# A gated cross-attention block: where TensorE does the other stages' products within a place of the loop

## The chip, the cores and the metric

One core of a Trainium2 chip runs the whole kernel in one launch. The metric is the device time of that core in microseconds (us). Three runs of the kernel before took 4387.34 to 4391.15 us, with a median of 4389.28.

## The reference

x is (128 sequences, 128 tokens, 256), ctx the same shape. Four blocks follow each other, each adding to x:

```python
x = x + tanh(g_xattn[0]) * L0_xattn(layernorm(x), ctx, ctx, mask)   # 16 heads of 16, q = x, k = v = ctx
x = x + tanh(g_ffn[0])   * L0_ffn(layernorm(x), ...)                # 8 experts of 64, the best one counts
x = x + tanh(g_xattn[1]) * L1_xattn(layernorm(x), ctx, key_mask, q_w, q_b, k_w, k_b, v_w, v_b)
x = x + tanh(g_ffn[1])   * L1_ffn(layernorm(x), ...)                # shared SwiGLU of 512, and 2 of 8 experts of 256
```

An attention is `softmax(mask(q k^T / 4)) v` for each of 16 heads. Softmax needs the maximum of each row of the scores.

## The kernel before, in words

A group is 4 sequences (512 tokens); there are 32 groups. `run_turn(i, ...)` is written once for each engine, and every engine goes through the same 32 **places** (`p` in `range(SLOTS)`) of a turn. In one turn the first attention is done for group i + 1 and the second one for group i, along with what lies between them. Turns -2, -1, 0, 30, 31 and 32 are written out with parts left out; turns 1 to 29 are a hardware loop. Behind the loop comes the expert part (L1067 and after), which the change doesn't touch. The order of work is written out by hand: each engine does its instructions strictly as the text says, and semaphores make it wait.

An attention of a group is 16 **units** of work (a sequence and 4 heads each), one for each place: places 0 to 15 start the units of the first attention, places 16 to 31 those of the second. A unit goes through these steps, on the engines named, the lags in places:

- place p, TensorE `scores` (L781, L786): scores of unit p in bank SQ. VectorE `maxima` (L1412): the negated maximum of each row. `scores` of p + 1 waits for it.
- at even places, TensorE `turn_maxima` (L797): turns the maxima of the two units before into bank OB; VectorE `copy_maxima` (L1417) copies them to mT. At places 2, 6, 10, ... `turn_maxima` first waits for `divide` (L1395 to L1400) to have read OB.
- place p + 3, TensorE `scores_turned` (L809, L813, L816): the scores of the unit with keys on the partitions, less the maxima in mT, in one of two banks. Here they are called the turned scores. The mask matmul L809 is there in the first attention alone.
- place p + 4, ScalarE `exponentials` (L1152, L1154); place p + 5, POOL `low_probabilities` (L644).
- place p + 6, TensorE `values` (L837): 12 small matmuls into bank OB. At even places it waits for `copy_maxima` of the same place, as both use OB.

Between these steps TensorE does the products of the other stages, at fixed places: keys (p 1, 2), the second half of the first expert block (3, 4), values of the second attention (5, 6), a count (7), transpositions of normalised rows (8, 9, 15, 17, 25) and of the context (19, 21), queries (10), logits (11, 27), `shared_first` (12, 13, 14, 16, 17, 19, 21, 22) and `shared_second` (17 to 20, 22 to 24, 26) of the shared SwiGLU, the tokens' transposition (29) and `ffn0_first` (27, 28, 29, 31). Places 0 and 30 have none. VectorE's part of a place stands in this order: `divide`, `maxima`, at even places `copy_maxima`, and then what the other stages need: e.g. `ffn0_split` (L1431, L1433, p 1 and 2), `measure_two` (p 5, 6), `turned_low` (L1352, p 9, 10, 26), `gate_rows` (p 12, 13, 17, 20), `swiglu_product` (L1440, L1444), `low` (L1352: of the context as CT_l at p 20 and 22), `top1_rows` (L1472 to L1479, p 28), which makes the tokens. POOL's `inverse_std` and ScalarE's `normalise` (L1168) stand behind `measure_one` and `measure_two`. The product of a shared stage goes on to ScalarE (L1188) and POOL (L657), which also scatters rows in places 17 to 24 (L665).

Of the kernel before, what the change touches and what calls it, by code (L numbers as in the profile page):

```python
# [34 lines left out]
ST_LAG, EXP_LAG, LOW_LAG, AV_LAG = 3, 4, 5, 6  # L35
# [64 lines left out]
def build(nc, a, out):  # L100
# [11 lines left out]
    with ExitStack() as ctx:  # L112
# [628 lines left out]
        def _(pe):  # L741
# [3 lines left out]
            at = W_COLS["W1"][0]  # L745
# [44 lines left out]
            def turn_maxima(l, g, u, whole):  # L790

                k = u // 2
                pe.wait_ge(max_done[l].sem, max_done[l].at(g, u))
                if whole:
                    l_, g_, s_ = whole
                    pe.wait_ge(o_read[l_].sem, o_read[l_].at(g_, s_))
                pe.transpose(maxT, negmax[:, k % 2, :], idb[:, :]).then_inc(t_ready[l].by(k), 1)  # L797

            def scores_turned(l, g, v, two_before):
                s, j = divmod(v, 4)  # L800
                tok = slice(s * P, (s + 1) * P)
                bank = ST[v % 2]
                k = v // 2
                pe.wait_ge(mt_ready[l].sem, mt_ready[l].at(g, k))
                if two_before:
                    l_, g_, v_ = two_before
                    pe.wait_ge(exp_done[l_].sem, exp_done[l_].at(g_, (v_, 1)))
                if l == 0:
                    pe.matmul(ps[:, bank, :].rearrange("p (n q) -> p n q", n=4), maskb[:, s, :],  # L809
                              idb[:, :].unsqueeze(1).to_broadcast([P, 4, P]), start=True, stop=False,  # L810
                              skip_group_check=True)
                for c in range(4):
                    pe.matmul(by_heads(bank)[:, c // 2, c % 2, :], pick[:, 4 * (v % 2) + c, :], mT[:, k % 2, :],  # L813
                              start=(l == 1 and c == 0), stop=False, skip_group_check=True)
                for t in range(KT):
                    mm = pe.matmul(by_heads(bank)[:, t, :, :], KS[l][:, j, t, tok], QS[l][:, j, :, t, tok],  # L816
                                   start=False, stop=True, skip_group_check=True)
                mm.then_inc(st_ready[l].by(v), 1)
# [96 lines left out]
            def push_others(n):  # L915

                pe.matmul(ps[:, F0[n], :], expert_of[:, 2 * n:2 * n + 2, :].rearrange("r e h -> r (e h)"),
                          tokT[:, :], start=False, stop=True, skip_group_check=True).then_inc(e_g1.by(n), 1)
# [41 lines left out]
            def run_turn(i, l0, l1, pre, f1):  # L960
                def at(p):
                    return unit(i, p, l0, l1, f1)

                def whole_before(p):

                    done = at(p - AV_LAG)
                    return (done[0], done[1], done[2] // 4) if done and done[2] % 4 == 3 else None

                for p in range(SLOTS):
                    if at(p):  # L970
                        scores(*at(p), at(p - 1))
                    if at(p - ST_LAG):
                        scores_turned(*at(p - ST_LAG), at(p - ST_LAG - 2))
                    if p % 2 == 0 and at(p - 1):
                        turn_maxima(*at(p - 1), whole_before(p - 1))
                    if l1:
                        if p in (1, 2):

                            pe.wait_ge(e_act.sem, e_act.at(i, p))
                            keys(i, p - 1)  # L980
                        if p in (3, 4):
                            ffn0_second(i, 2 * p - 6)
                            ffn0_second(i, 2 * p - 5)
                        if p in (5, 6):
                            pe.wait_ge(lo["k"].sem, lo["k"].at(i, p - 5))
                            kept_values(i, p - 5)
                        if p == 7:
                            pe.wait_ge(resid["b"].sem, resid["b"].at(i, SEQS - 1))
                            count_keys(i)
                        if p == 8:  # L990
                            pe.wait_ge(lo["v1"].sem, lo["v1"].at(i, 1))
                            turn(i, "c", xn, (T, T + 1))
                        if p == 10:
                            queries(i, 0)
                            queries(i, 1)
                    if f1:
                        if p == 9:
                            if l1:
                                pe.wait_ge(nan_made.sem, nan_made.at(i, 0))
                            turn(i - 1, "d", xd, F)  # L1000
                    if f1 and p == 11:
                        logits(i - 1, "d", "router_w", XD, F[1])
                    if f1:
                        if p == 13 and l1:
                            pe.wait_ge(lo["qc"].sem, lo["qc"].at(i, KT - 1))
                        if p in SHARED_AT:
                            shared_first(i - 1, SHARED_AT.index(p))
                        if p == 15:
                            ranks(i - 1)
                        if p in SECOND_AT:  # L1010
                            shared_second(i - 1, SECOND_AT.index(p))
                    if pre:
                        if p == 15:
                            if l1:
                                pe.wait_ge(lo["qc"].sem, lo["qc"].at(i, KT - 1))
                            turn(i + 2, "a", xn, (T, T), [0])
                        if p == 17:
                            pe.wait_ge(lo["qa"].sem, lo["qa"].at(i + 2, 0))
                            turn(i + 2, "a", xn, (T, T), [1])
                        if p == 19:  # L1020
                            pe.wait_ge(lo["qa"].sem, lo["qa"].at(i + 2, 1))
                            turn_context(i + 2, 0)
                        if p == 21:
                            pe.wait_ge(lo["ct"].sem, lo["ct"].at(i + 2, 0))
                            turn_context(i + 2, 1)
                    if l0:
                        if p == 25:
                            if pre:
                                pe.wait_ge(lo["ct"].sem, lo["ct"].at(i + 2, 1))
                            elif l1:  # L1030
                                pe.wait_ge(lo["qc"].sem, lo["qc"].at(i, KT - 1))
                            if f1:
                                pe.wait_ge(prod.sem, prod.at(i - 1, STEPS - 1))
                            turn(i + 1, "b", xn, (T, T + 1))
                        if p == 27:
                            logits(i + 1, "b", "Wg", XT, T + 1)
                            ffn0_first(i + 1, 1)
                        if p == 28:
                            if f1:
                                pe.wait_ge(summed.sem, summed.at(i - 1, 1))  # L1040
                            elif l1:
                                pe.wait_ge(nan_made.sem, nan_made.at(i, 0))
                            ffn0_first(i + 1, 0)
                        if p == 29:
                            turn_tokens(i + 1)
                            ffn0_first(i + 1, 3)
                        if p == 31:
                            pe.wait_ge(tokT_ready.sem, tokT_ready.at(i + 1, 0))
                            push_others(0)
                            push_others(1)  # L1050
                            ffn0_first(i + 1, 2)
                            push_others(2)
                            push_others(3)
                    if at(p - AV_LAG):
                        l, g, v = at(p - AV_LAG)
                        turned_here = at(p - 1) if p % 2 == 0 else None
                        if v >= 4:
                            values(l, g, v, (l, g, v // 4 - 1), turned_here)
                        elif l == 0:
                            values(l, g, v, (1, i - 1, SEQS - 1) if f1 else None, turned_here)  # L1060
                        else:
                            values(l, g, v, (0, i + 1, SEQS - 1) if l0 else None, turned_here)

            turns(run_turn, pe.Fori)


# [710 lines left out]
```

## Time and profile before

| | us |
|---|---|
| median of 3 runs | 4389.28 |
| the profiled execution | 4385.97 |
| its span | 4384.2 |
| TensorE busy | 3504.7 (80%) |
| VectorE busy | 2874.9 (66%) |
| POOL busy | 2657.5 (61%) |
| ScalarE busy | 2401.0 (55%) |

Times of the trace count from the start of the span. PE is TensorE, PEld its weight loads, DVE VectorE, ACT ScalarE, POOL GpSimd. A row of a timeline gives start, duration, engine, line, operation, what is written and read, and in brackets the idle time of the engine just before it with what ended it. Matmuls overlap: the duration of one is longer than the distance to the next. A row of the windows gives the stretch, its length, the busy time (and instructions) of PE, PEld, DVE, ACT and POOL, the granted clock PEclk, the DMA share and GB/s. PEclk 1.00 is the full TensorE clock of 2.4 GHz, 0.50 is 1.2 GHz.

### The profile page before, as it was taken

How to read it: one execution, taken by the hardware profiler on the slowest of the kernel's cores; microseconds unless marked ns; L12 is line 12 of the kernel's file. 1: busy time of each engine (PE TensorE's matmuls, PEld its weight loads, DVE VectorE, ACT ScalarE, POOL GpSimd, SP SyncE). 2: the span in 40 equal slices, each digit the busy share in tenths (PEclk: the TensorE clock that was granted, in tenths of full speed). 3: DMA queues.
4: the chain of work that ended last, by engine and by line, in shares of the span. 5: the costliest groups of instructions: out<-in, count | busy, mean ns of one | idle time of the engine just before them, and what ended most of it. 6: DMA issues, size and time to landing. Idle time of an engine off the chain costs nothing. (4 is left out here: it accounts for less than half of the span.)

```text
span 4384.2 us, 116488 instructions
## 1 busy us (share of the span) xinstructions
PE 3504.7 (80%) x40080; PEld 2574.5 (59%) x40081; DVE 2874.9 (66%) x8102; ACT 2401.0 (55%) x4289; POOL 2657.5 (61%) x3097
## 2 busy tenths in 40 slices
PE   3898989989899898888989898889898659998000
PEld 2566666666666666666666666666666447776000
DVE  5677777777777777777766777767776555554333
ACT  3666666666666666666666666666665435554000
POOL 5466666666666666666666666665665455554776
PEclk9899999999999999999999999999999779999555
DMA  3333333333333333333333333333322334444666
GB/s 101 102 87 92 93 87 87 87 87 87 92 91 91 89 88 91 92 92 90 94 96 88 87 92 93 91 87 87 87 75 58 99 107 145 147 146 144 203 201 191
DMA packets 290302, 453.74 MB, mean 103 GB/s; under 512 B 39910, under 2 KB 164604, under 8 KB 289532
## 3 DMA queue, kind: packets, MB, share of 16 engines
q1 hardware_dynamic: 251388, 341.79, 28.3%
q0 software_dynamic: 38400, 104.91, 8.2%
q8 instruction: 346, 5.67, 0.6%
q14 instruction: 168, 1.38, 0.1%
HBM read 253.62 MB, written 174.06 MB: 98 GB/s over the span
## 5 line engine op out<-in xcount | busy, mean ns | idle before, releaser
L644 POOL TENSOR_TENSOR prob<-prob 128x512 f16<-128x512 f32 x1024 | 1207.4, 1188 | 172.8 <-ACT prob L1154 170.3
L1412 DVE TENSOR_REDUCE negmax<-ps 128x4 bf16<-128x512 f32 x1024 | 700.3, 684 | 630.6 <-PE ps L786 626.0
L1152 ACT ACTIVATE prob<-ps,lnP 128x512 f32<-128x512 f32 x1024 | 700.9, 684 | 233.0 <-PE ps L816 232.1
L1154 ACT ACTIVATE prob<-ps,lnP 128x512 f16<-128x512 f32 x1024 | 704.9, 688 | 0.0
L837 PE MATMUL ps<-V_h,prob 128*128 128x17 f16 x8192 | 468.8, 172 | 39.1 <-DVE mT L1417 30.9
L837 PEld LDWEIGHTS ps<-V_h,prob 128*128 128x128 f16 x8192 | 417.7, 97 | 107.6 <-issue 37.5
L786 PE MATMUL ps<-key_stack,query_stack 128*128 128x128 f16 x4096 | 410.1, 224 | 18.3 <-DMA query_stack<-queries_laid_out 11.8
L813 PE MATMUL ps<-mT,pick 128*128 128x128 bf16 x4096 | 411.3, 225 | 16.3 <-ACT prob L1154 15.7
L837 PE MATMUL ps<-V_l,prob 128*128 128x17 f16 x4096 | 409.0, 171 | 0.0
L816 PE MATMUL ps<-query_stack,key_stack 128*128 128x256 f16 x2048 | 405.6, 281 | 0.0
L722 POOL DMA_INDIRECT x_after_a<-slot_rows,ridx x272 | 258.1, 949 | 227.7 <-PE ps L1073 180.4
L652 POOL TENSOR_TENSOR x_after_c<-att,x_after_b 128x256 f32<-128x256 f32 x128 | 92.7, 724 | 486.8 <-DVE att L1400 486.8
L657 POOL TENSOR_TENSOR hid<-hid 128x256 f16<-128x256 f32 x256 | 175.8, 687 | 305.4 <-ACT hid L1188 302.1
L813 PEld LDWEIGHTS ps<-mT,pick 128*128 128x128 bf16 x4096 | 301.7, 101 | 88.1 <-ACT prob L1154 23.1
L837 PEld LDWEIGHTS ps<-V_l,prob 128*128 128x128 f16 x4096 | 337.7, 97 | 23.3 <-issue 0.3
L786 PEld LDWEIGHTS ps<-key_stack,query_stack 128*128 128x128 f16 x4096 | 285.0, 99 | 87.9 <-issue 22.8
L1188 ACT ACTIVATE hid<-hid 128x256 f16<-128x256 f32 x256 | 107.0, 418 | 375.1 <-DVE hid L1444 375.1
L734 POOL DMA_INDIRECT key_stack<-ydram,yidx x256 | 246.7, 964 | 99.7 <-issue 83.2
L847 PE MATMUL ps<-XD_h,WH 128*128 128x256 f16 x1024 | 295.2, 288 | 2.2 <-DVE hid L1444 2.1
L847 PE MATMUL ps<-XD_l,WH 128*128 128x256 f16 x1024 | 294.6, 288 | 0.0
L847 PE MATMUL ps<-XD_h,WL 128*128 128x256 f16 x1024 | 294.5, 288 | 0.0
L665 POOL DMA_INDIRECT slot_rows<-xd,slot_i x256 | 257.6, 1006 | 45.2 <-issue 44.3
(282 smaller groups left out, 9275.8 us busy)
## 6 DMA issues: line engine op xcount, KB each, us to landing
query_stack<-queries_laid_out SPq DMA_DIRECT2D x384, 128.0 KB, 4.0
key_stack<-keys_laid_out SPq DMA_DIRECT2D x192, 256.0 KB, 3.8
ydram<-x_ln SPq DMA_DIRECT2D x136, 256.0 KB, 2.1
x_ln<-in_x SPq DMA_DIRECT2D x32, 512.0 KB, 4.0
ctx_in<-in_ctx SPq DMA_DIRECT2D x32, 512.0 KB, 3.8
queries_laid_out<-Q_h SPq DMA_DIRECT2D x64, 256.0 KB, 2.1
queries_laid_out<-Q_l SPq DMA_DIRECT2D x64, 256.0 KB, 2.4
x_in<-in_x SPq DMA_DIRECT2D x32, 512.0 KB, 5.5
```

The source lines that it names most:

```text
L644: pool.tensor_tensor(PL[:, v % 4, :], P32[:, v % 4, :], PH[:, v % 4, :], ALU.subtract)\
L665: pool.indirect_dma_start(slot_rows[:, :], bass.IndirectOffsetOnAxis(slot_i[:, c:c + 1], 0), xd[:, s, :].bitcast(I32), None).then_inc(scat ...
L722: pool.indirect_dma_start(r_in[i % 2][:, h_, :].bitcast(I32), None, slot_rows[:, :], bass.IndirectOffsetOnAxis(ridx[:, h_, i:i + 1], 0))\
L734: pool.indirect_dma_start(c_y[i % 2][:, c, :], None, ydram[:, :], bass.IndirectOffsetOnAxis(yidx[:, n:n + 1], 0))\
L786: mm = pe.matmul(by_heads(SQ)[:, t, e, :], QS[l][:, j, e, t, tok], KS[l][:, j, t, tok], start=(l == 1 and t == 0 and e == 0), stop=True, s ...
L813: pe.matmul(by_heads(bank)[:, c // 2, c % 2, :], pick[:, 4 * (v % 2) + c, :], mT[:, k % 2, :], start=(l == 1 and c == 0), stop=False, skip ...
L816: mm = pe.matmul(by_heads(bank)[:, t, :, :], KS[l][:, j, t, tok], QS[l][:, j, :, t, tok], start=False, stop=True, skip_group_check=True)
L837: mm = pe.matmul(O[:, h, :], (PH, PL)[pp][:, v % 4, c * P:(c + 1) * P], V[l][pv][:, s * HEADS + h, :], start=(j == 0 and c == 0 and n == 0 ...
L847: mm = pe.matmul(out_, w(pw, name, k, m * P, P), src[px][:, k, tok], start=(start and n == 0), stop=(stop and bias is None and n == 3 * KT ...
L1152: act.activation(P32[:, v % 4, :], src, ACT.Exp, bias=lnP[:, :], scale=scale)\
L1154: act.activation(PH[:, v % 4, :], src, ACT.Exp, bias=lnP[:, :], scale=scale)\
L1412: dve.tensor_reduce(negmax[:, k % 2, 4 * r:4 * r + 4], ps[:, SQ, :].rearrange("p (c k) -> p c k", c=4), AX, ALU.max, negate=True).then_inc ...
```

## The change

In `run_turn` of TensorE the calls of `scores_turned` and `turn_maxima` move from ahead of all products of the other stages to behind them, and stand just ahead of `values`. Nothing is added or removed, and the texts of the other engines are the same.

```diff
                 for p in range(SLOTS):
                     if at(p):
                         scores(*at(p), at(p - 1))
-                    if at(p - ST_LAG):
-                        scores_turned(*at(p - ST_LAG), at(p - ST_LAG - 2))
-                    if p % 2 == 0 and at(p - 1):
-                        turn_maxima(*at(p - 1), whole_before(p - 1))
                     if l1:
                         if p in (1, 2):
...
                             push_others(2)
                             push_others(3)
+                    if at(p - ST_LAG):
+                        scores_turned(*at(p - ST_LAG), at(p - ST_LAG - 2))
+                    if p % 2 == 0 and at(p - 1):
+                        turn_maxima(*at(p - 1), whole_before(p - 1))
                     if at(p - AV_LAG):
```

TensorE's instructions of place 8 of the loop, from the scores to the first matmul of the values, before (in brackets the semaphores that a row waits for):

```order
L781 MATMUL ps<-mask_bias,idb 128x512 [waits max_done0]
L786 MATMUL ps<-key_stack,query_stack 128x128 x4
L807 REGISTER_ALU [waits mt_ready0]
L809 MATMUL ps<-idb,mask_bias 128x512 [waits exp_done0]
L813 MATMUL ps<-mT,pick 128x128 x4
L816 MATMUL ps<-query_stack,key_stack 128x256 x2
L797 MATMUL ps<-idb,negmax 8x128 [waits max_done0]
L759 MATMUL ps<-id,xn 128x128 [waits xn_ready_c,low_v1]
L759 MATMUL ps<-id,xn 128x128 [waits xn_ready_c] x3
L759 MATMUL ps<-id,xn 128x128 x4
L824 REGISTER_ALU
L837 MATMUL ps<-V_h,prob 128x17 [waits plo_done0,mt_ready0]
```

And the same place of the changed kernel:

```order
L781 MATMUL ps<-mask_bias,idb 128x512 [waits max_done0]
L786 MATMUL ps<-key_stack,query_stack 128x128 x4
L759 MATMUL ps<-id,xn 128x128 [waits xn_ready_c,low_v1]
L759 MATMUL ps<-id,xn 128x128 [waits xn_ready_c] x3
L759 MATMUL ps<-id,xn 128x128 x4
L807 REGISTER_ALU [waits mt_ready0]
L809 MATMUL ps<-idb,mask_bias 128x512 [waits exp_done0]
L813 MATMUL ps<-mT,pick 128x128 x4
L816 MATMUL ps<-query_stack,key_stack 128x256 x2
L797 MATMUL ps<-idb,negmax 8x128 [waits max_done0]
L824 REGISTER_ALU
L837 MATMUL ps<-V_h,prob 128x17 [waits plo_done0,mt_ready0]
```

The eight transpositions of the normalised rows went ahead of L809 to L797, and L797 now stands next to the L837 that waits for mt_ready, the copy that L797 enables.

TensorE at place 29 before, where the tokens of group i + 1 are turned (L909) and `ffn0_first` follows (L847):

```order
L786 MATMUL ps<-key_stack,query_stack 128x128 [waits max_done1]
L786 MATMUL ps<-key_stack,query_stack 128x128 x3
L807 REGISTER_ALU [waits mt_ready1]
L813 MATMUL ps<-mT,pick 128x128 [waits exp_done1]
L813 MATMUL ps<-mT,pick 128x128 x3
L816 MATMUL ps<-query_stack,key_stack 128x256 x2
L909 MATMUL ps<-id,tokens 128x128 [waits tok_ready]
L909 MATMUL ps<-id,tokens 128x128 x3
```

And in the changed kernel:

```order
L786 MATMUL ps<-key_stack,query_stack 128x128 [waits max_done1]
L786 MATMUL ps<-key_stack,query_stack 128x128 x3
L909 MATMUL ps<-id,tokens 128x128 [waits tok_ready]
L909 MATMUL ps<-id,tokens 128x128 x3
L847 MATMUL ps<-XT_h,WH 128x512
```

The wait for the tokens moved ahead of the turned scores, which now stand behind six L847 matmuls.

## Rows read from the trace of the kernel before

**Rows 1.** The page: span, and busy time by engine

```profile
span 4384.2 us, 116488 instructions
PE 3504.7 (80%) x40080; PEld 2574.5 (59%) x40081; DVE 2874.9 (66%) x8102; ACT 2401.0 (55%) x4289; POOL 2657.5 (61%) x3097
```

**Rows 2.** Line L903: count, durations, first and last start

```profile
L903 PE MATMUL ps<-key,ones x32: 167/168/178, 146.1 to 3394.4; 128*128 128x4 f16 x32
```

**Rows 3.** Windows: stages of places 2, 6, 20 and 28; the turn; behind place 25

```profile
2119.59:2121.31 1.72, 1.72 (x8) 0.60 (x8) 1.69 (x4) 0.24 (x1) 1.72 (x2) 1.00 0.02 5
2135.22:2137.16 1.94, 1.94 (x15) 1.19 (x15) 1.79 (x6) 0.62 (x2) 1.71 (x2) 1.00 0.03 10
2177.51:2178.17 0.66, 0.66 (x7) 0.59 (x7) 0.66 (x3) 0.66 (x2) 0.63 (x2) 1.00 0.33 74
2205.26:2206.57 1.31, 1.31 (x8) 0.60 (x8) 1.23 (x16) 1.22 (x2) 0.00 (x0) 1.00 0.86 290
2112.11:2217.91 105.80, 94.02 (x1134) 68.77 (x1134) 75.79 (x229) 66.72 (x122) 66.15 (x79) 0.95 0.33 90
2194.98:2202.30 7.32, 7.19 (x65) 5.39 (x66) 3.46 (x9) 6.78 (x12) 5.72 (x7) 0.53 0.22 71
```

**Rows 4.** Waits of TensorE from 1000 to 3000: total, times, longest

```profile
PE ps L797 <- DVE att L1400: 26.9, 82, 0.5
...
PE ps L837 <- DVE mT L1417: 15.2, 38, 0.4
```

**Rows 5.** Timeline of TensorE, places 0 and 4

```profile
2113.09 0.22 PE L797 MATMUL ps<-idb,negmax 128*8 128x128 bf16 x1
2113.70 0.19 PE L837 MATMUL ps<-V_h,prob 128*128 128x17 f16 x1 [0.39 <-DVE mT L1417]
...
2127.41 0.22 PE L797 MATMUL ps<-idb,negmax 128*8 128x128 bf16 x1
2127.56 0.28 PE L930 MATMUL ps<-WH,hid 128*128 128x256 f16 x1
```

**Rows 6.** Timelines of VectorE and TensorE, places 2 to 4 and 6 to 8

```profile
2119.90 0.20 DVE L1417 COPY mT<-ps 8x128 bf16<-8x128 bf16 x1
...
2126.21 0.39 PE L781 MATMUL ps<-mask_bias,idb 128*128 128x512 bf16 x1
...
2135.53 0.20 DVE L1417 COPY mT<-ps 8x128 bf16<-8x128 bf16 x1
...
2139.03 0.39 PE L781 MATMUL ps<-mask_bias,idb 128*128 128x512 bf16 x1
```

**Rows 7.** Line L1433: durations least/median/most in ns

```profile
L1433 DVE SCALAR_TENSOR_TENSOR hid<-hid x128: 691/693/1667, 127.4 to 3381.7; 128x512 f16<-128x512 f32 x128
```

**Rows 8.** Timeline of TensorE, the transpositions of place 8

```profile
2141.89 0.77 PE L759 MATMUL ps<-id,xn 128*128 128x128 f32 x5 [0.16 <-ACT xn L1168]
```

**Rows 9.** Timelines of TensorE and VectorE, place 10

```profile
2147.11 0.39 PE L809 MATMUL ps<-idb,mask_bias 128*128 128x512 bf16 x1 [0.60 <-ACT prob L1154]
...
2148.26 1.27 DVE L1352 SCALAR_TENSOR_TENSOR XD_l<-ps,XD_h 128x512 f16<-128x512 f32 x2
```

**Rows 10.** Timelines of VectorE and TensorE, places 12 to 14

```profile
2155.34 0.20 DVE L1417 COPY mT<-ps 8x128 bf16<-8x128 bf16 x1
...
2159.85 0.42 DVE L1444 SCALAR_TENSOR_TENSOR hid<-hid,ps 128x256 f32<-128x256 f32 x1
...
2160.95 0.22 PE L797 MATMUL ps<-idb,negmax 128*8 128x128 bf16 x1 [0.24 <-DVE att L1400]
```

**Rows 11.** Timeline of TensorE, place 21

```profile
2182.12 0.66 PE L766 MATMUL ps<-id,ctx_in 128*128 128x128 f32 x4 [1.50 <-DVE CT_l L1352]
```

**Rows 12.** Timeline of TensorE, place 25

```profile
2194.98 2.71 PE L759 MATMUL ps<-id,xn 128*128 128x128 f32 x8 [3.72 <-ACT xn L1168]
```

**Rows 13.** Timelines of VectorE and TensorE, places 28 and 29

```profile
2207.43 0.17 DVE L1479 TENSOR_SCALAR tokens<-oh 128x32 f16<-128x32 f32 x1
...
2207.66 0.40 PE L909 MATMUL ps<-id,tokens 128*128 128x128 f16 x4
```

## The prediction

> **What bounds the kernel now.** The page comes first: a span of 4384.2 us, TensorE the busiest engine with 3504.7 us [rows 1]. The program's loop covers the first 3.54 ms of it; the expert part behind is the same text before and after. The groups by line give the length of one turn: the one matmul of L903 runs once a turn, 32 times, from 146.1 to 3394.4, so a turn takes 3248.3 / 31 = 104.8 us [rows 2]. I take the turn from 2112.11 to 2217.91, 105.8 us long, as the pattern, with TensorE busy for 94.02 of it [rows 3]. The waits of 1000 to 3000 (19 turns) say that TensorE waits little for these: for the copy of the maxima 38 times, 15.2 us in all, so twice a turn for 0.40; for the divisions 82 times, 26.9 us [rows 4]. So in the loop TensorE is the bound, and its order is nearly closed: nearly every place starts when the place before ends. The change adds no work and no DMA, passes no queue of SP or POOL, and moves no instruction of another engine. It must therefore be priced by what TensorE waits for in the new order, and by what the others then get late.
>
> Below, D is how far TensorE is behind the old timetable at the start of a place, within one turn. A stage of W us now runs ahead of the turned scores and the turning of the maxima (T, L797).
>
> **The return.** values() of an even place waits for the copy of the maxima (L1417) that T has just enabled, since both use bank OB. At place 0, which has no stage, values start 0.61 after T, 0.39 of it idle; at place 4 the stage starts 0.15 after T and hides the copy [rows 5]. In the new order nothing stands between. The even places 2 to 28 all have a stage: 14 places, each 0.61 - 0.15 = 0.46 longer. Cover: none is left. 14 x 0.46 = 6.4.
>
> **What is given back.** T waits for a division at places 2, 14 and 22 (0.24 at place 14 [rows 10]; I count 0.2 and 0.3 for its sisters, around the mean of 26.9 / 82 [rows 4]), and the turned scores of place 10 wait 0.60 for an exponential [rows 9]. A stage ahead covers these. Alone, the return and this give 6.4 - 1.4 = 5.0 a turn.
>
> **What gets late on VectorE.** The copy stands in VectorE's queue ahead of the rest of its place; this rest, and the maxima of the next place behind it, now start W later. Step by step:
> - Places 2 and 3. The copy starts at 2119.90; VectorE then works without a gap until the maxima of place 3 end, and place 4 starts at 2126.21, just behind [rows 6]. T comes W = 1.72 later [rows 3] less its division and a VectorE lag of 0.4 there, so the copy is 1.3 late and place 4 too: D = 1.3. Place 4 adds its return: 1.8.
> - Places 6 and 7, the same pattern: copy at 2135.53, place 8 at 2139.03 [rows 6], W = 1.94 [rows 3], 0.3 absorbed: D = 1.8 + 1.6 = 3.4.
> - Place 8. The transpositions wait for ScalarE's rows already [rows 8], whose chain starts at measure_two behind the same copy: 3.4 late too. What stood ahead of that wait (turned scores 0.66, three passes of 512 columns at 0.22; T and its 0.70 to the values) now stands behind: + 1.36, D = 4.8. Place 9 loses its two short waits: 4.5. Place 10: + 0.46 - 0.60, so 4.3.
> - Place 11. XD_l takes 1.27 behind the copy [rows 9], the logits now ask for it at once: + 0.4. Place 12: + 0.46. D = 5.15.
> - Place 14. shared_first(2) waits for the product that ends at 2160.27, which is 4.93 behind the copy of 2155.34 [rows 10]. The copy moves by D + 1.3; so the product is ready at 2166.2. The stage asks for it directly behind the scores, at 2160.95 - 0.24 - 0.82 + 5.2 = 2165.1 (0.82 are the turned scores and T's start): a new wait of 1.1. With return and division D = 6.5. Places 16, 18: 7.45.
> - Places 20 and 21. TensorE waits 1.50 for CT_l at 2182.12 [rows 11], and VectorE makes it behind the copy of place 20, which moves by D + 0.66 [rows 3] = 8.1. The wait ends 8.1 later, and the turned scores (0.44 here, without mask) stand behind: D = 8.55.
> - Place 25. TensorE waits 3.72 for ScalarE's rows [rows 12]. Their chain runs over POOL from the product of place 20, also 8.1 late. The returns of places 22 and 24 drown in this wait. The turned scores follow at the low clock, 0.8: D = 8.9.
> - Places 26, 27: return 0.46, and XT_l 0.4 late: 9.75.
> - Places 28, 29. The tokens are ready at 2207.60 (row at 2207.43) and TensorE turns them at 2207.66, with no slack [rows 13]. They are made behind the copy of place 28, which now waits for W = 1.31 [rows 3]; this wait ends 9.75 + 1.31 = 11.06 later and 0.44 of turned scores stand behind it: D = 11.5. Places 30 and 31 add nothing; ScalarE's exponential of place 0 gets 2.2 later, but its Gelus still end ahead of VectorE's need.
>
> **Sum.** 11.5 us a turn. 29 loop turns and four partial ones outside the loop, together about 31 turns: + 356. The profiled execution took 4385.97 (span 4384.2), so 4742; the median of the runs shown, 4389.28, is 3.3 above it: **4745**.
>
> **A rule against one term.** TensorE's place 4 hangs on VectorE's splits of place 2, which L1433 shows at 691 ns least and up to 1667 [rows 7]. The Trainium skill (SBUF — State Buffer, Who interferes with whom) says that a VectorE instruction with two SBUF inputs and a GpSimd instruction that reads SBUF exclude each other for the whole instruction. By that rule the splits, started 1.3 later, could fall behind POOL's run and lose up to 1 us each; the sum would be 10.2 a turn, 4705. The long and short durations agree with it; I keep 11.5.
>
> **Rivals.**
> - *Only the return.* If VectorE has more slack than the pattern turn shows, D is 5.0 a turn: 4389 + 155 = 4544. For it: VectorE is idle 30 of 105.8 us [rows 3]. Against: places 4, 8 and 29 start within 0.1 of VectorE's last word.
> - *The clock falls oftener.* After the 3.72 wait the mean granted clock is 0.53 over 7.32 us [rows 3], the level of 1.2 GHz; that spell costs about 3.4. The new waits at places 7 to 9 and 14 may bring a second and a third of half that length: 5 a turn more, + 160, 4905. Against: after the 1.50 wait of place 21 it stayed at 2.4 GHz. The Trainium skill (TensorE: Matmul & The Clock Gate, What's actually happening) has the low clock as the default, which activity releases; the trace agrees in its two levels.
> - *Faster.* Stages done earlier by 0.66 to 0.88 feed ScalarE, VectorE and POOL earlier; if the chain behind place 20 started by its tanh and not by the copy, the waits of 3.72 and 1.50, the low clock behind them (3.4) and the 1.4 above could go: 10.0 against 6.4, so - 3.6 a turn, 4389 - 112 = 4277. It decides by whether VectorE's copy of place 20 comes before its product. In the queue it does, so I hardly believe it.
> - *Nothing measurable.* Return and gains cancel: needs 5.0 of further gain from the same chain.
>
> **Chances.** Forecast 0.62; clock 0.18; only the return 0.15; faster 0.03; same 0.02. About 0.2% (9 us) is what a measurement of this kernel can tell from no change. The range leaves out the return alone and what lies below (0.20): its low end, 4590, is 6.5 a turn, the return and half of VectorE's part without places 3 and 14; its high end, 4920, takes in the clock rival.
>
> **What would show it.** Right: waits of L837 for L1417 sixteen times a turn instead of twice; new waits of L847 for the product at place 14, of L909 for L1479; longer waits of L759 for L1168; divisions no longer ahead of L797; a turn of some 116 to 117. The step on VectorE is wrong if the returns are there but the turn is 110. All is wrong if L837 shows no new wait.

## The result and the profile after

The changed kernel takes 4743.79 us (median of four runs, 4729.6 to 4752.36) against 4389.6: a ratio of 1.0804, 95% interval 1.0773 to 1.0835. 4745 was forecast. The end came out; several terms of the sum did not, and they made up for each other, so part of the agreement is luck. The page of the kernel after answers to [rows 1]:

```profile
span 4750.6 us, 116488 instructions
PE 3598.7 (76%) x40080; PEld 2624.8 (55%) x40081; DVE 2838.6 (60%) x8102; ACT 2422.7 (51%) x4289; POOL 2646.8 (56%) x3097
PEclk9899999999999999999999999999999869999555
```

As many instructions as before; VectorE and POOL are even a little less busy. TensorE is busy for 94 us more, at the same work: part of it ran at a lower clock (below). The once-a-turn matmul of L903, answering to [rows 2]:

```profile
L903 PE MATMUL ps<-key,ones x32: 177/178/178, 146.2 to 3759.3; 128*128 128x4 f16 x32
```

So a turn takes 3613.1 / 31 = 116.55 us instead of 104.78: + 11.77, where 11.5 was forecast, and 31 x 11.77 = 365 is the difference of the spans (366). The profiled execution is the slowest of the four; by the medians it is 354 / 31 = 11.4. These figures include the partial turns. The whole turns of the loop between 1000 and 3000 last 105.8 us in the mean before and 117.3 after, 11.5 more. What TensorE waits for from 1000 to 3000, now 17.2 turns instead of 19.1, answers to [rows 4] (total, times, longest):

```profile
PE ps L837 <- DVE mT L1417: 94.9, 272, 0.5
PE ps L759 <- ACT xn L1168: 79.3, 57, 3.6
...
PE ps L781 <- issue: 54.6, 17, 3.5
...
PE ps L766 <- DVE CT_l L1352: 36.8, 17, 2.5
...
PE ps L909 <- DVE tokens L1479: 22.5, 17, 1.3
...
PE ps L781 <- DVE negmax L1412: 17.8, 17, 1.1
...
PE ps L884 <- DVE XT_l L1352: 8.4, 17, 0.5
PE ps L797 <- DVE att L1400: 8.4, 17, 0.5
PE ps L847 <- DVE hid L1444: 7.0, 17, 0.4
PE ps L884 <- DVE XD_l L1352: 4.8, 17, 0.3
```

and in the kernel before, the rows of the same view that were not shown:

```profile
PE ps L759 <- ACT xn L1168: 54.5, 67, 3.7
PE ps L781 <- issue: 47.9, 19, 2.9
PE ps L766 <- DVE CT_l L1352: 29.8, 19, 2.0
...
PE ps L809 <- ACT prob L1154: 11.3, 19, 0.6
PE ps L813 <- ACT prob L1154: 6.9, 27, 0.6
```

Each total divided by its number of turns (17.16 and 19.09) and subtracted gives this account of a turn:

| us a turn | before | after | change |
|---|---|---|---|
| return of the copy (L837 for L1417) | 0.80 | 5.53 | + 4.73 |
| normalised rows (L759 for L1168) | 2.85 | 4.62 | + 1.77 |
| tokens (L909) | 0 | 1.31 | + 1.31 |
| XT_l, XD_l, product (L884, L847) | 0 | 1.18 | + 1.18 |
| maxima (L781 for L1412) | 0 | 1.04 | + 1.04 |
| head of the loop (L781, issue) | 2.51 | 3.18 | + 0.67 |
| CT_l (L766) | 1.56 | 2.14 | + 0.58 |
| divisions (L797 for L1400) | 1.41 | 0.49 | - 0.92 |
| exponentials (L809, L813) | 0.95 | 0 | - 0.95 |

With two smaller waits that are gone (0.63) it makes + 8.8. The other 3.0 us are not waits. They go with the clock. The mean granted clock of the whole execution is 0.897 over 4750.6 us, before it was 0.910 over 4384.2. Time lost to a lower clock is estimated as (1 - clock) x span: 489 us against 395, 94 more, or 3.0 a turn. That is also how much longer TensorE is busy. The windows show where the clock fell, in the turn from 2105.69 (second row: behind the wait of place 21; third: behind the wait for the tokens; fourth: place 25; fifth: places 8 and 9):

```profile
2105.69:2225.29 119.60, 99.56 (x1133) 71.45 (x1134) 74.94 (x229) 67.66 (x123) 65.36 (x79) 0.91 0.30 79
2185.23:2189.00 3.77, 3.77 (x28) 2.77 (x25) 1.35 (x4) 1.62 (x3) 3.42 (x5) 0.55 0.14 43
2212.60:2216.30 3.70, 3.64 (x18) 1.97 (x19) 1.79 (x3) 0.60 (x1) 0.00 (x0) 0.54 0.41 136
2198.49:2202.50 4.01, 3.84 (x31) 2.88 (x32) 0.10 (x1) 4.01 (x8) 2.54 (x3) 0.57 0.65 181
2137.30:2144.00 6.70, 6.20 (x40) 4.69 (x41) 2.34 (x7) 6.30 (x12) 3.34 (x5) 0.52 0.01 2
```

This turn is 3 us longer than the mean. The waits are the same in every whole turn to a few hundredths (place 21: 2.13 to 2.16, once 2.46), but the clock behind them isn't, and the turns last from 114.5 to 121.1 us. Of the 16 whole turns from 1047.77 to 2925.28 all have a low spell at place 8, 6 have it last through place 9, 6 have one behind the wait of place 21 and 5 one behind the wait for the tokens. In the next turn, for instance, the clock fell at place 8 but not behind place 21 nor behind the tokens:

```profile
2256.90:2260.80 3.90, 3.54 (x26) 2.31 (x27) 0.50 (x4) 3.90 (x8) 3.30 (x5) 0.56 0.00 0
2302.00:2305.80 3.80, 3.76 (x50) 3.52 (x50) 2.64 (x6) 2.90 (x6) 3.62 (x5) 1.00 0.34 78
2330.20:2334.00 3.80, 3.23 (x39) 2.18 (x39) 3.00 (x7) 2.16 (x4) 0.20 (x1) 1.00 0.42 125
```

Nor is the spell behind place 21 new. The kernel before has it in 13 of its 18 whole turns from 1054.16 to 2958.55, behind a wait of 1.50 to 2.01. The pattern turn of the prediction is one of the 5 without it, whose waits are 1.49 to 1.50. A turn with it, and then the pattern turn:

```profile
1230.69 0.66 PE L766 MATMUL ps<-id,ctx_in 128*128 128x128 f32 x4 [1.57 <-DVE CT_l L1352]
...
1230.69:1235.50 4.81, 4.44 (x40) 3.28 (x41) 3.98 (x10) 3.28 (x7) 4.49 (x5) 0.70 0.20 49
2183.30:2187.10 3.80, 3.43 (x47) 2.86 (x44) 2.92 (x9) 3.18 (x8) 3.45 (x5) 1.00 0.15 45
```

Place by place, (1 - clock) x time is about 5.5 us a whole turn before and 8.1 after. New are 2.3 at places 8 and 9 and 0.5 at place 29; behind place 21 it is 0.6 less than before, at places 25 to 28 the same, at the head of the loop 0.2 more.

Timelines of TensorE and VectorE in the turn from 2105.69, places 6 to 8, 14, 21, 25 and 29:

```profile
2131.36 0.22 PE L797 MATMUL ps<-idb,negmax 128*8 128x128 bf16 x1
2131.88 0.18 PE L837 MATMUL ps<-V_h,prob 128*128 128x17 f16 x1 [0.31 <-DVE mT L1417]
...
2131.61 0.21 DVE L1417 COPY mT<-ps 8x128 bf16<-8x128 bf16 x1 [1.48 <-PE ps L797]
...
2134.96 0.39 PE L781 MATMUL ps<-mask_bias,idb 128*128 128x512 bf16 x1 [1.05 <-DVE negmax L1412]
...
2136.45 0.73 PE L759 MATMUL ps<-id,xn 128*128 128x128 f32 x2 [0.88 <-ACT xn L1168]
...
2160.03 0.28 PE L847 MATMUL ps<-XD_h,WH 128*128 128x256 f16 x1 [0.41 <-DVE hid L1444]
...
2183.98 0.66 PE L766 MATMUL ps<-id,ctx_in 128*128 128x128 f32 x4 [2.15 <-DVE CT_l L1352]
...
2198.49 1.86 PE L759 MATMUL ps<-id,xn 128*128 128x128 f32 x4 [3.57 <-ACT xn L1168]
...
2212.66 0.29 PE L909 MATMUL ps<-id,tokens 128*128 128x128 f16 x1 [1.32 <-DVE tokens L1479]
```

The first three rows are the return: L797, VectorE idle until it and then the copy, TensorE idle until that. The rest are the waits on VectorE's late work, as the prediction named them; those of places 21 and 25 were there before, at 1.50 and 3.72 in the pattern turn.

### The profile page after: what moved, and what is told of

Its sections match the earlier page's. It is cut to its first block and busy times, and to the rows that moved or that the text cites. A ratio compares the mean times of both kernels' runs of the same rounds, so it can differ in the third digit from the quotient of the medians.

```text
span 4750.6 us, 116488 instructions
## 1 busy us (share of the span) xinstructions
PE 3598.7 (76%) x40080; PEld 2624.8 (55%) x40081; DVE 2838.6 (60%) x8102; ACT 2422.7 (51%) x4289; POOL 2646.8 (56%) x3097
## 5 line engine op out<-in xcount | busy, mean ns | idle before, releaser
L644 POOL TENSOR_TENSOR prob<-prob 128x512 f16<-128x512 f32 x1024 | 1186.9, 1169 | 367.2 <-ACT prob L1154 364.7
L1412 DVE TENSOR_REDUCE negmax<-ps 128x4 bf16<-128x512 f32 x1024 | 700.1, 684 | 402.8 <-PE ps L786 399.1
L837 PE MATMUL ps<-V_h,prob 128*128 128x17 f16 x8192 | 471.1, 172 | 183.5 <-DVE mT L1417 176.4
L837 PEld LDWEIGHTS ps<-V_h,prob 128*128 128x128 f16 x8192 | 407.7, 97 | 265.3 <-DVE mT L1417 200.1
L1417 DVE COPY mT<-ps 8x128 bf16<-8x128 bf16 x512 | 107.5, 210 | 603.6 <-PE ps L797 603.0
L813 PE MATMUL ps<-mT,pick 128*128 128x128 bf16 x4096 | 422.2, 229 | 0.0
L837 PE MATMUL ps<-V_l,prob 128*128 128x17 f16 x4096 | 409.1, 171 | 0.0
L813 PEld LDWEIGHTS ps<-mT,pick 128*128 128x128 bf16 x4096 | 328.9, 103 | 129.2 <-issue 33.7
L759 PE MATMUL ps<-id,xn 128*128 128x128 f32 x768 | 201.8, 373 | 186.3 <-ACT xn L1168 177.1
L837 PEld LDWEIGHTS ps<-V_l,prob 128*128 128x128 f16 x4096 | 338.1, 97 | 7.6
L781 PE MATMUL ps<-mask_bias,idb 128*128 128x512 bf16 x512 | 205.1, 401 | 140.3 <-issue 89.0
L847 PE MATMUL ps<-XD_h,WH 128*128 128x256 f16 x1024 | 288.9, 282 | 14.5 <-DVE hid L1444 14.4
```

The source lines that it names most:

```text
L644: pool.tensor_tensor(PL[:, v % 4, :], P32[:, v % 4, :], PH[:, v % 4, :], ALU.subtract)\
L781: pe.matmul(ps[:, SQ, :].rearrange("p (n k) -> p n k", n=4), idb[:, :], maskb[:, s:s + 1, :].to_broadcast([P, 4, P]), start=True, stop=Fal ...
L837: mm = pe.matmul(O[:, h, :], (PH, PL)[pp][:, v % 4, c * P:(c + 1) * P], V[l][pv][:, s * HEADS + h, :], start=(j == 0 and c == 0 and n == 0 ...
L847: mm = pe.matmul(out_, w(pw, name, k, m * P, P), src[px][:, k, tok], start=(start and n == 0), stop=(stop and bias is None and n == 3 * KT ...
L1412: dve.tensor_reduce(negmax[:, k % 2, 4 * r:4 * r + 4], ps[:, SQ, :].rearrange("p (c k) -> p c k", c=4), AX, ALU.max, negate=True).then_inc ...
```

## The experiments

Ratios are against the kernel before (4389 to 4390 us). "A turn" is from L903 as above, and "the clock's part" is (1 - clock) x span as above.

**Only the turned scores behind the stages.** `turn_maxima` goes back, directly behind `scores`:

```diff
                         scores(*at(p), at(p - 1))
+                    if p % 2 == 0 and at(p - 1):
+                        turn_maxima(*at(p - 1), whole_before(p - 1))
...
                     if at(p - ST_LAG):
                         scores_turned(*at(p - ST_LAG), at(p - ST_LAG - 2))
-                    if p % 2 == 0 and at(p - 1):
-                        turn_maxima(*at(p - 1), whole_before(p - 1))
```

> The changed kernel, with turn_maxima put back ahead of the stages; only the turned scores stand behind them. Theory (the cost comes with the turning of the maxima, whose copy TensorE waits for and VectorE queues its work behind): the turned scores alone cost what stands behind a wait at places 8, 21, 25 and 29 (0.66 + 0.44 + 0.8 + 0.44) less the 0.60 of place 10, so 1.8 us a turn, about 4445 us, and L837 waits for L1417 twice a turn again. Rival (late turned scores make late exponentials and values): above 4600.

4497.77 us, ratio 1.025 (1.0233 to 1.0267), a turn of 108.31: + 3.5, twice the 1.8 of the theory and far below the rival. The waits (same view as above):

```profile
PE ps L797 <- DVE att L1400: 94.6, 146, 0.9
...
PE ps L837 <- DVE mT L1417: 1.1, 5, 0.3
```

The edit did more than was meant: it also took the turned scores away from between the scores and L797, where they had covered the divisions, which now cost 94.6 / 18.5 = 5.1 us a turn, 3.7 more than before. The returns are nearly gone, those of places 0 and 30 too, where two a turn were expected. The net of + 3.5 holds both and does not price the turned scores. Losing the cover of the divisions costs waits of 3.7, losing that of the copy 4.7 (table above).

**Only the turning of the maxima behind the stages.** `scores_turned` goes back behind `scores`, `turn_maxima` stays ahead of `values`:

```diff
                         scores(*at(p), at(p - 1))
+                    if at(p - ST_LAG):
+                        scores_turned(*at(p - ST_LAG), at(p - ST_LAG - 2))
...
-                    if at(p - ST_LAG):
-                        scores_turned(*at(p - ST_LAG), at(p - ST_LAG - 2))
                     if p % 2 == 0 and at(p - 1):
                         turn_maxima(*at(p - 1), whole_before(p - 1))
```

> The changed kernel, with the turned scores put back ahead of the stages; only turn_maxima stands behind them. Theory: most of the loss stays, about 9.5 us a turn, so 4685 us, with sixteen waits of L837 for L1417 a turn. Rival (the turned scores are the cause): below 4500.

4595.37 us, ratio 1.0467 (1.0449 to 1.0484), a turn of 111.50: + 6.7, less than the 9.5 of the theory and more than the rival. The waits:

```profile
PE ps L837 <- DVE mT L1417: 92.6, 275, 0.5
...
PE ps L781 <- DVE negmax L1412: 40.3, 36, 1.2
```

The returns alone are + 4.4 a turn; the mean clock from 1000 to 3000 is 0.94 (0.95 before, 0.93 in the changed kernel). The maxima are the larger part; the turned scores are not small.

**The turned scores alone, priced anew.** The new order at odd places only, where no maxima are turned:

```diff
-                    if at(p - ST_LAG):
+                    if at(p - ST_LAG) and p % 2 == 0:
                         scores_turned(*at(p - ST_LAG), at(p - ST_LAG - 2))
...
+                    if at(p - ST_LAG) and not (p % 2 == 0):
+                        scores_turned(*at(p - ST_LAG), at(p - ST_LAG - 2))
```

> The new order at odd places alone, where no maxima are turned; the even places stand as before. It prices the turned scores by themselves. Theory: they only cost where they now stand behind a wait (0.44 at places 21 and 29, 0.8 at 25), about 1.7 us a turn, 4440 us. Rival 1 (nothing: they fill the same time on either side): 4385 to 4400. Rival 2 (late exponentials are a cause of their own): above 4500.

4490.4 us, ratio 1.0235 (1.0218 to 1.0252), a turn of 107.91: + 3.1 where 1.7 was expected. Per turn the waits for the normalised rows rise by 1.5 (80.2 / 18.5 against 2.85), the head of the loop by 0.7, CT_l by 0.6, and 0.95 for exponentials goes:

```profile
PE ps L759 <- ACT xn L1172: 80.2, 60, 4.3
PE ps L781 <- issue: 59.8, 18, 3.5
PE ps L766 <- DVE CT_l L1356: 39.7, 18, 2.5
```

That and smaller changes of the other waits make some 1.8; the clock's part grew by another 1.0 (mean clock 0.905 over 4481.2). Turned scores behind a stage have a price of their own, at the odd places about 3 us a turn. About a third of it may be place 31, which alone cost 1.1 on the kernel before (below).

**The order of the two exchanged.** Both stay behind the stages, but `turn_maxima` comes first, so that the turned scores run while VectorE copies:

```diff
-                    if at(p - ST_LAG):
-                        scores_turned(*at(p - ST_LAG), at(p - ST_LAG - 2))
                     if p % 2 == 0 and at(p - 1):
                         turn_maxima(*at(p - 1), whole_before(p - 1))
+                    if at(p - ST_LAG):
+                        scores_turned(*at(p - ST_LAG), at(p - ST_LAG - 2))
```

> The changed kernel, with turn_maxima ahead of the turned scores (both still behind the stages), so that the turned scores, 0.44 to 0.66 us, cover the return of the copy. Theory (the return is 0.37 us sixteen times a turn, and VectorE's lateness grows with every 0.44 to 0.66 that the copy comes later): the sixteen waits of L837 for L1417 go (5.5 us a turn), the waits for VectorE get shorter by about 2 us, the division of place 30 costs 0.4 more; 6.5 to 7 us a turn less, 4530 us. Rival (the copy itself is not on the path; what costs is that the turned scores are late): above 4650.

4567.77 us, ratio 1.0413 (1.0395 to 1.043), a turn of 110.71: 5.8 less than the changed kernel, where 6.5 to 7 were expected. The returns fell to 5.8 / 18.1 = 0.3 a turn:

```profile
PE ps L837 <- DVE mT L1417: 5.8, 20, 0.3
```

Half of the loss goes with the exchange of two neighbours, and everything else stays behind the stages. The return fell by 5.2 and the clock's part by 1.1 (0.900 over 4566.6). The 2 us of shorter waits for VectorE that were expected did not come. Those for the product, XT_l and XD_l fell by 0.9 together; those for divisions, maxima, CT_l and the normalised rows grew by 1.8. So this run shows the return, and that the other waits together do not shrink with a copy 0.44 to 0.66 earlier.

**A second copy.** In the changed kernel VectorE copies the turned maxima to a spare tile first:

```diff
                 dve.wait_ge(t_ready[l].sem, t_ready[l].at(g, k))
+                dve.tensor_copy(spare[0:8, :], maxT)
                 dve.tensor_copy(mT[0:8, k % 2, :], maxT).then_inc(mt_ready[l].by(k), 1)
```

> The changed kernel, with a second, idle copy of the turned maxima (to a spare tile) ahead of the one that TensorE waits for. Theory: every return and everything on VectorE behind it gets longer by one such copy, 0.14 to 0.2 us sixteen times a turn, 2.2 to 3.2 us a turn, so 4810 to 4845 us. Rival (the return is covered by something else): below 4770.

4806.46 us, ratio 1.0948 (1.0921 to 1.0974), a turn of 118.38, 1.8 more: the wait of the values went from 5.53 to 129.1 / 16.9 = 7.6 a turn. At 63 us more it lies a little below the range given. The longer return passes on to the time nearly in full.

**VectorE's copy at the end of its place.**

```diff
-                    if p % 2 == 0 and at(p - 1):
-                        l, g, u = at(p - 1)
-                        copy_maxima(l, g, u // 2)
...
                         if p == 28:
                             top1_rows(i + 1, link_b)
+                    if p % 2 == 0 and at(p - 1):
+                        l, g, u = at(p - 1)
+                        copy_maxima(l, g, u // 2)
```

> The changed kernel, with VectorE's copy of the maxima put at the end of its place, behind the work of the other stages. Theory (about half of the loss is VectorE's work queued behind the late copy): the waits of L847 for L1444, of L909 for L1479, of L781 for L1412 at place 8 and the longer one of L766 for L1352 go, the returns stay; 4540 to 4640 us, 4565 likeliest. Rival 1 (all of the loss is TensorE's own wait for the copy): no change, 4744. Rival 2 (VectorE is still busy when TensorE turns the maxima, so that the returns grow by as much): above 4700.

4867.53 us, ratio 1.1094 (1.1075 to 1.1112), a turn of 120.23: slower than the changed kernel, as the second rival said. The waits for product, tokens, maxima, XT_l and CT_l did vanish from the list, but the copy now came when VectorE was through:

```profile
PE ps L837 <- DVE mT L1417: 287.5, 265, 4.7
```

17.3 us a turn instead of 5.5. That the other waits vanished fits the theory, but does not show it: TensorE is itself held up for as much as 4.7 us at a place, and would find late work ready. What is shown is that moving the copy back only swaps several waits for a longer one.

**The old order at places 28 and 29 alone**, all others new:

```diff
-                    if at(p - ST_LAG):
+                    if at(p - ST_LAG) and p in (28, 29):
                         scores_turned(*at(p - ST_LAG), at(p - ST_LAG - 2))
-                    if p % 2 == 0 and at(p - 1):
+                    if p % 2 == 0 and at(p - 1) and p in (28, 29):
                         turn_maxima(*at(p - 1), whole_before(p - 1))
```

(and the same calls with `not (p in (28, 29))` ahead of `values`)

> The changed kernel, with the old order at places 28 and 29 alone. Theory: the wait of L909 (1.31 us a turn), the return of place 28, the turned scores behind that wait and the fall of the clock behind it go: 3 us a turn less, 4650 us. Rival (the wait is only displaced, the turn ends no earlier): 4725 or more.

4691.64 us, ratio 1.0685 (1.0667 to 1.0703), a turn of 114.67: 1.9 less than the changed kernel. The wait of L909 is gone, as forecast; the gain of 1.9 lies below the 3 expected. The waits fell by about 1.4 in all, of it 1.3 for the tokens, 0.35 for returns, and the normalised rows wait 0.2 longer (84.1 / 17.4 = 4.8 a turn). The clock's part fell by 0.3 only (0.898 over 4693.4): the spell behind the tokens was there in 5 of 16 turns.

**gate_rows behind CT_l, on the kernel before and on the changed one.** This was to test the chain named for places 21 and 25.

```diff
-                        if p == 20:
-                            gate_rows(i - 1, 3, link_d)
...
+                    if f1 and p == 20:
+                        gate_rows(i - 1, 3, link_d)
                     if l0:
                         if p == 26:
```

> The kernel before, with VectorE's gate_rows(3) of place 20 (2.9 us in the trace) put behind the product and CT_l of that place. This asks whether the chain named for places 21 and 25 is the true one: copy of place 20, gate_rows, product, CT_l and POOL. Theory: CT_l is ready 2.9 us earlier, the wait of L766 (1.57 us a turn) goes, POOL's run can start 1.6 us earlier; about 1.5 us a turn less, 4343 us. Rival (POOL or ScalarE sets the wait of place 25 by itself, and takes back what place 21 gains): 4385 to 4395.

4391.71 us, ratio 1.0004 (0.9994 to 1.0014): nothing. The wait for CT_l (1.56 a turn) is gone, but TensorE now waits 42.4 / 19.1 = 2.2 a turn for the next maxima:

```profile
PE ps L786 <- DVE negmax L1412: 42.4, 19, 3.2
```

> The same edit on the changed kernel. Theory: the wait of L766 (2.14 us a turn) goes, and with it the fall of the clock behind it (0.55 mean over 3.77 us in the turn that was read); 2 to 4 us a turn less, 4650 to 4680 us. Rival (place 25 takes it back): above 4720.

4778.82 us, ratio 1.0886 (1.0868 to 1.0904): 35 us slower than the changed kernel, with 40.1 us of the same new wait, about as long as the one for CT_l had been. The 35 us are mostly clock: its part grew by 27 us (0.892 over 4782.2, 516 against 489). Both theories fell: gate_rows still stood ahead of the maxima of place 21. What binds place 21 is then all that VectorE has between the copy of place 20 and those maxima, not CT_l for itself; the next run asks this.

**gate_rows and keep_gates at place 25**, on the kernel before:

```diff
-                        if p == 20:
-                            gate_rows(i - 1, 3, link_d)
-                        if p == 24:
+                        if p == 25:
+                            gate_rows(i - 1, 3, link_d)
                             keep_gates(i - 1, link_d)
```

> The kernel before, with VectorE's gate_rows(3) and keep_gates moved from places 20 and 24 to place 25, where VectorE is idle for 5.9 us in the turn that was read. In the first try gate_rows stood ahead of the maxima of place 21 still, and the wait only changed its name. Theory (VectorE's queue between the copy of place 20 and the maxima of place 21 sets the wait of place 21 and the start of the run of POOL to place 25): 1.5 us a turn less, 4340 us. Rival (POOL's own run sets place 25 and takes it back): 4380 to 4395.

4341.77 us, ratio 0.9895 (0.9879 to 0.9912), a turn of 103.12: 1.7 less, as the corrected theory said. No wait for CT_l nor for the maxima is left in the list; place 25 takes 1.0 back (L759 75.5 / 19.4 = 3.9 a turn against 2.85). Two calls were moved here and no run moved keep_gates alone; the wait that went is the one that gate_rows stood ahead of.

**And the turned scores between two pieces of the stage** at places 10, 14 and 22:

```diff
                             queries(i, 0)
+                            turned_part(p)
                             queries(i, 1)
...
                 wide(ps[:, HB[k % 2], 0:HALF], "sw1", j, XD, tok)
+                if between:
+                    between()
...
-                            shared_first(i - 1, SHARED_AT.index(p))
+                            shared_first(i - 1, SHARED_AT.index(p), (lambda: turned_part(p)) if p == 14 else None)
+                            if p == 22:
+                                turned_part(p)
```

(`turned_part` makes the two calls that stood ahead of the stage at these places)

> The same, and at places 10, 14 and 22 the turned scores and the maxima stand between two pieces of the stage: one piece ahead covers the wait for the exponential or the division (0.60, 0.24 and 0.37 us), the other behind covers the return. Theory: 1.2 us a turn less than without, 4305 us. Rival (what stands behind the copy on VectorE is later by the first piece and takes the gain back): no better than without.

4327.49 us (4325.89 to 4338.11), ratio 0.9868 (0.9851 to 0.9884), the fastest of these kernels. It is 14 us below the one without, where 37 were expected, and the two intervals overlap by a little, so this step is likely and not shown. The 0.6 for the exponential of place 10 is gone, but L847 now waits 0.3 at two places for VectorE: a part of the rival came too.

**The new order at place 31 alone**, on the kernel before:

```diff
-                    if at(p - ST_LAG):
+                    if at(p - ST_LAG) and p != 31:
                         scores_turned(*at(p - ST_LAG), at(p - ST_LAG - 2))
...
+                    if at(p - ST_LAG) and not (p != 31):
+                        scores_turned(*at(p - ST_LAG), at(p - ST_LAG - 2))
```

> The kernel before, with the new order at place 31 alone, the last of the turn. TensorE's idle time at the head of the loop (L781, no releaser shown) is 2.5 us a turn in every kernel with the old order there and 3.2 to 3.3 in every one with the new order, which the prediction had not foreseen. Theory (the order of place 31 sets it): 0.7 us a turn more, 4408 to 4415 us. Rival (it comes from the state of the other engines in the changed kernels, and not from this place): 4385 to 4394.

4431.34 us, ratio 1.0102 (1.0085 to 1.0119), a turn of 105.88: + 1.1. The theory holds as to the place, not as to the size: the idle time at the head of the loop went from 2.5 to 61.2 / 18.9 = 3.2, and the rows of place 25 are waited for 0.5 longer. These two are about all of the + 1.1. The prediction had counted place 31 at nothing.

## Why the prediction was right in the end, and where it was not

The mean lateness D at the start of a place, over the 16 whole turns after and the 18 before, against the forecast:

| start of place | forecast | mean | | start of place | forecast | mean |
|---|---|---|---|---|---|---|
| 4 | 1.3 | 0.4 | | 22 | 8.55 | 7.1 |
| 8 | 3.4 | 2.4 | | 26 | 8.9 | 8.4 |
| 9 | 4.8 | 4.9 | | 28 | 9.75 | 8.6 |
| 13 | 5.15 | 5.1 | | 30 | 11.5 | 10.85 |
| 15 | 6.5 | 5.8 | | end of turn | 11.5 | 11.5 |
| 20 | 7.45 | 6.1 | | | | |

- **TensorE is the bound, its order nearly closed: right.** No other engine's instruction moved and the whole difference is 31 turns of 11.8 us, 8.8 of them more waits of TensorE.
- **The return: right as a mechanism, over-priced.** Sixteen waits a turn instead of two: 272 in 17 turns. But T to values takes 0.52 and not 0.61 where VectorE is not still busy with the maxima, as it was at place 0 from which the price came. 0.52 - 0.15 = 0.37 at 14 places is 5.2, not 6.4. The exchange of the two neighbours and the second copy show that it passes on to the time.
- **What is given back: 1.4 forecast, 1.9 measured.** The short waits of L813 for exponentials went as well.
- **Places 2 to 4: missed.** D was 0.4 at place 4 where 1.3 was forecast, and 2.4 at place 8 where 3.4 was. In the turn from 2105.69 VectorE took 5.4 us from the copy to the end of the maxima of place 3, not 6.25. The splits of L1433 fell from 1123 to 901 ns in the mean of 1000 to 3000, and there are four a turn: 0.9 us. Here the rule that the prediction set aside fits better than its own term. The Trainium skill (SBUF — State Buffer, Who interferes with whom) has a VectorE instruction with two SBUF inputs and a GpSimd one that reads SBUF shut each other out. The rows agree: of the two splits of place 2, the one that began within POOL's run took 1.53 us and the one behind its end 0.69. VectorE and POOL at place 2, after:

```profile
2114.73 0.21 DVE L1417 COPY mT<-ps 8x128 bf16<-8x128 bf16 x1 [1.18 <-PE ps L797]
...
2116.30 1.53 DVE L1433 SCALAR_TENSOR_TENSOR hid<-hid 128x512 f16<-128x512 f32 x1
...
2118.20 0.69 DVE L1433 SCALAR_TENSOR_TENSOR hid<-hid 128x512 f16<-128x512 f32 x1
...
2113.72 3.56 POOL L644 TENSOR_TENSOR prob<-prob 128x512 f16<-128x512 f32 x3
```

- **Places 8 and 9: right in kind,** the rows waited for and the turned scores behind them; D = 4.9 at place 9 against 4.8. The end is luck: D grew by 2.5 over place 8 where 1.4 was forecast, as the clock was 0.70 to 0.73 in its mean, and that made up for the missing 1.0 of places 2 to 7.
- **Place 14: over-priced,** 0.41 of new wait against 1.1, and D = 5.8 at place 15 against 6.5.
- **Place 21: right in kind, over-priced,** D = 7.1 at place 22 against 8.55; what was missing before it came through unchanged. The reason was only half: the maxima of place 21 bind as well as CT_l does, as the gate_rows experiments show. In the turn from 2105.69 alone D is 8.7, because there the clock had been low through place 9.
- **Place 25: forecast from a rare turn.** The wait of 3.72 is there in 5 of 18 turns, the ones in which the clock stays at 1.00 behind place 21; in the others it is 2.01. By the prediction's steps the changed kernel should wait 3.72 + 8.1 - 9.5 = 2.3 there; it waits 3.57 in every turn. D came out within 0.5 all the same. That the chain to place 25 runs over POOL was argued and not tested by itself.
- **Places 28 and 29: right,** a wait of 1.32 for the tokens, and D grew by 2.25 from place 28 to 30 where 1.75 was forecast; undoing the order there gave 1.9 of the 3 us expected.
- **Two terms were missing.** The clock, which had been a rival and not a term: about 3 us a turn. It fell in every turn behind the waits of 1.05 and 0.88 at place 8, and in some turns behind the 2.15 and the 1.32, all shorter than the 3.72 that the prediction took as its example. Its argument that the clock had stayed up behind the 1.50 of place 21 was a reading of one of the 5 turns in which it did; in 13 of 18 it had fallen. (The price of that rival was also mis-added: 5 a turn is 155 us, 4900.) And the head of the loop, 0.7.
- So of 11.5 forecast, roughly 8.8 are waits; the sum was too high there by 2.7 and left out 3.0. The turned scores, counted at 2.3 us a turn in all (0.66, 0.44, 0.8 and 0.44) and 1.7 at the odd places, measured 3.1 at the odd places alone.
- Returns, turned scores and the rest do not add up exactly: 6.7 (maxima only) and 3.1 (odd places only) leave 2 of 11.8, for the even places' turned scores and what both do together. This was not split further.

## What to carry to other kernels

A short step whose result comes back from another engine wants work behind it, and one that waits for another engine wants work ahead of it; when both hold, as for the turning of the maxima here, putting all of the cover on one side costs each time, here 0.37 us where the return lost it. A place between two pieces of work spares that, but is not enough: with the two neighbours exchanged the turning stands between a stage and the turned scores, and the kernel is still 4.1% slower than before. What stands behind such a step in the other engine's queue is part of its price, and a wait that vanishes must be followed to the next one that is bound by the same queue: moving gate_rows past CT_l gave nothing, moving it past the maxima gave 1%. A pattern turn must be compared with its neighbours first: here its wait of 3.72 and its clock behind place 21 were those of 5 turns in 18. When a sum of many small waits comes out right, look at its terms before trusting the method: here the waits were over-priced by as much as the clock was left out.

## What was not expected of the hardware

- The granted clock fell to about half behind waits much shorter than the 3.72 of place 25, and not every time. Behind 1.05 and 0.88 close together it fell in 16 turns of 16 (0.56 over 3.9 us in one); behind 1.32 in 5 of 16 (0.54 over 3.7); behind 2.13 to 2.46 in 6 of 16 (0.55 over 3.8). In the kernel before it fell behind the wait of place 21 in 13 of 18 turns (waits of 1.50 to 2.01) and stayed at 1.00 in 5 (1.49 to 1.50). So the length of the wait alone does not decide it. A kernel with many short waits on TensorE pays for them a second time, here 3 us a turn beside 8.8.
- TensorE's idle time at the head of the hardware loop depends on what stands in the last place: 2.5 us with the turned scores ahead of the last products, 3.2 with them behind. The trace names no releaser, and the cause stays open.
